# Five identity matmuls ahead of a bilinear-interaction kernel are dropped, and the bias of layer 1 moves to just ahead of layer 1

## The edit

The five matmuls of the identity are gone. The bias of layer 1, one matmul of 2 rows into 128x256, moves from behind turn 1 to behind the products of unit 24, ahead of layer 1 on the first tile.

```diff
-WARM = 5
...
-    steps = [("turn", 0), ("turn", 1), ("bias", 1)]
+    steps = [("turn", 0), ("turn", 1)]
...
         steps += [("tile", t) for t, after in enumerate(TILE_AFTER) if after == u]
+        steps += [("bias", 1)] * (LAYER1_AFTER[0] == u)
         steps += [("layer1", t) for t, after in enumerate(LAYER1_AFTER) if after == u]
...
             pe.wait_ge(ident_in, 16)
-            for _ in range(WARM):
-                nc.tensor.matmul(turn_ps[:, P:2 * P], ident_sb[:, :], ident_sb[:, :], start=True, stop=True)
```

## What the kernel has to compute

```python
e = stack([tbl_f[ids[:, f]] for f in range(32)], axis=1)        # 512 x 32 x 64
p, q = e[:, row_idx, :], e[:, col_idx, :]                       # 496 pairs i < j
z = einsum('bpe,fpe,bpf->bp', p, kernel, q)                     # kernel: 64 x 496 x 64
h = concatenate([z, dense_ctx], axis=1)                         # 512 x 512
h = maximum(h @ W_top1 + b_top1, 0)                             # 512 x 512
h = maximum(h @ W_top2 + b_top2, 0)                             # 512 x 256
y = h @ W_top3                                                  # 512 x 1
```

## Where the time went without the edit

| | us |
|---|---|
| time, median of 3 (range) | 69.54 (68.91 to 69.61) |
| span of the profiled execution, slowest core | 67.0 |
| spans of cores 0 to 3 | 55.6, 55.5, 55.1, 55.9 |
| spans of cores 4 to 7 | 64.2, 67.0, 64.3, 67.0 |
| PE busy in the slowest core | 45.8 |
| share of PE in the chain that ended last | 48% |
| share of "another core or an unknown queue" in it | 22% |

### Its profile

How to read it: one execution, slowest core, us unless ns; L and a number is a source line. 1 busy time by engine, 2 the same in 40 slices (tenths; PEclk the granted TensorE clock), 3 DMA queues, 4 the chain that set the end, 5 groups by cost and what they waited for, 6 DMA issues and landing times.

```text
span 67.0 us, 878 instructions; the slowest of 8 cores (55.1 to 67.0 us)
## 1 busy us (share of the span) xinstructions
PE 45.8 (68%) x224; PEld 27.6 (41%) x224; DVE 35.5 (53%) x72; ACT 30.1 (45%) x185; POOL 30.5 (46%) x49
## 2 busy tenths in 40 slices
PE   0039799910000000899799999999899999999960
PEld 0039357600000000964454445655446435865940
DVE  2791111010000002347879759999988998997330
ACT  5200111000000002536678998999980997958000
POOL 1387786877868300000003676133983538980000
PEclk9999999999999999999999999999999999999999
DMA  0576479889998999799999999782000000000000
GB/s 0 65 207 132 92 143 264 158 213 190 264 259 128 330 171 254 202 267 386 323 301 315 328 334 341 227 275 64 5 0 0 0 0 0 0 5 0 10 0 0
DMA packets 5155, 10.47 MB, mean 156 GB/s; under 512 B 1176, under 2 KB 1438, under 8 KB 5022
## 3 DMA queue, kind: packets, MB, share of 16 engines
q1 hardware_dynamic: 4638, 9.89, 53.1%
q0 software_dynamic: 512, 0.53, 4.3%
HBM read 10.41 MB, written 0.00 MB: 155 GB/s over the span
## 4 chain that ended last, share of the span: by engine, by line
PE 48%; another core or an unknown queue 22%; ACT 14%; issue 6%; DMA 5%; DVE 1%; SPq 1%
PE ring L415 30%; ACT prod L295 7%; ACT x_diag L288 5%; DMA ident_sb<-ident 5%; PE turn_ps L461 4%; PE turn_ps L375 4%; PE h_ps L430 2%; ACT x_nat L281 2%; PE ring L406 2%; PE ring L482 2%; PE turn_ps L382 2%; PE ring L455 1%; PE turn_ps L369 1%; PE ring L442 1%
## 5 line engine op out<-in xcount | busy, mean ns | idle before, releaser
L415 PE MATMUL ring<-k_sb,x_diag 128*128 128x512 f32 (+7 forms) x92 | 32.4, 489 | 0.0
L271 POOL TENSOR_TENSOR prod<-prod 128x64 f32<-128x64 f32 (+13 forms) x28 | 14.9, 536 | 23.0 <-DVE prod L328 21.7
L328 DVE TENSOR_TENSOR prod<-ring,x_nat 128x1024 f32<-128x1024 f32 (+7 forms) x23 | 19.5, 850 | 8.8 <-PE ring L415 8.4
L415 PEld LDWEIGHTS ring<-k_sb,x_diag 128*128 128x128 f32 x92 | 17.4, 214 | 9.9 <-issue 7.4
L288 ACT ACTIVATE x_diag<-turn_ps 64x128 f32<-64x128 f32 x28 | 7.6, 271 | 27.7 <-remote 15.0
L295 ACT ACTIVATE prod<-prod 128x64 f32<-128x64 f32 x70 | 16.8, 242 | 3.1 <-DVE prod L328 2.9
L261 POOL DMA_INDIRECT x_nat<-table,row_sb x16 | 15.3, 953 | 4.3 <-issue 4.0
L375 PE MATMUL turn_ps<-ident_sb,x_nat 128*128 128x128 f32 x12 | 3.8, 318 | 14.2 <-ACT x_nat L281 14.0
L295 ACT ACTIVATION_READ_ACCUMULATOR prod<-prod 128x1 f32 x70 | 13.1, 187 | 0.0
L313 DVE COPY x_diag<-turn_ps 64x128 f32<-64x128 f32 x4 | 1.2, 294 | 16.6 <-remote 11.4
L375 PEld LDWEIGHTS turn_ps<-ident_sb,x_nat 128*128 128x128 f32 x12 | 1.8, 150 | 17.4 <-ACT x_diag L288 16.5
(11 more groups left out here) (30 smaller groups left out, 17.9 us busy)
## 6 DMA issues: line engine op xcount, KB each, us to landing
k_sb<-kblocks SPq DMA_DIRECT2D x19, 256.0 KB, 4.1
k_sb<-kblocks SPq DMA_DIRECT2D x6, 512.0 KB, 7.5
w_sb<-w SPq DMA_DIRECT2D x1, 1024.0 KB
w_sb<-w SPq DMA_DIRECT2D x1, 512.0 KB
x_nat<-table,row_sb POOLq DMA_INDIRECT x16
ident_sb<-ident SPq DMA_DIRECT2D x1, 64.0 KB, 3.1
w_sb<-w SPq DMA_DIRECT2D x2, 32.0 KB
fold_sb<-fold SPq DMA_DIRECT2D x1, 32.0 KB
```

Of the source, the lines that this page charges most:

```text
L271: nc.gpsimd.tensor_tensor(prod[:, s, 0:half], prod[:, s, 0:half], prod[:, s, half:2 * half], ALU.add).then_inc(folds_done, 1)
L328: nc.vector.tensor_tensor(prod[:, s:s + 2 * n, :].rearrange("p (j g) e -> p j g e", j=2), ring[:, at:at + 2, 0:n * E].rearrange("p j (g e) ...
L415: last = nc.tensor.matmul(ring[:, at, 0:n * E], x_diag[:, 2 * k + par, :, :].rearrange("p h b -> p (h b)"), k_sb[:, s * E:(s + n) * E], st ...
```

## Timing with the edit

New time over old: 0.9897, so faster.

The changed kernel took 69.22 us, median of 20 runs (67.98 to 69.91), against 69.33 us for the kernel before (68.70 to 69.61, 20 runs in turn with it). The ratio is 0.9897, 95% interval 0.9861 to 0.9934: 1.0% faster. By all 20 and 20 runs the mean of the changed kernel is 0.11 us lower, with an interval of about -0.4 to +0.2 us worked out from the spread (standard deviations 0.25 us before, 0.53 changed): they show no clear gain, and a loss of 0.4 us lies outside.

A forecast was written before the change was run, and what follows sets the result against it. The prediction took one die's wait until about 26.4 us, then mostly TensorE to the end, as the bound. It summed 69.54 + 0.4 for the late bias - 0 for the early gain = 69.9 us, range 67.4 to 70.9.

The forecast's parts named there:

- the forecast loss of 0.4 us: Whole kernel: the bias adds 0.4 us between the last products and layer 1, and nothing is gained elsewhere.
- the starting time: Time of the kernel before from which the sum started: 69.54 us.
- What bounds the kernel: Slowest core: ACT and DVE wait for turn 3 until 26.41 us; from 26.4 us the chain is mostly TensorE.
- Dropping the identity matmuls gives nothing: Before turn 0: their 2.50 us fill idle TensorE time; the weight load still waits 0.23 us for gathered rows.
- The 0.7 us won early is swallowed: Before 13 us: moving the bias starts the first product some 0.7 us sooner, but the wait until 26.4 us absorbs it.
- the term that the sum put at 0: Ahead of the release at 26.4 us: the early gain takes 0 us off the time.
- The rival that was named: Release at 26.4 us not fixed: a core further ahead or less loaded is held less, about 67.5 us; faster by over 1%: 0.33.
- The bias costs 0.4 us at its new place: Between the last products and layer 1, where the chain is TensorE alone: the moved bias adds 0.4 us.
- The clock: Early TensorE: what identity matmuls do for the clock should not matter, as TensorE idles for 13 us afterwards.

## Afterwards

### Why the prediction was wrong

The prediction was 69.9 us (67.4 to 70.9), 0.5% slower, with "within 1%" likeliest. The time, 69.22, lies in the range, but the ratio, 0.9897, is on the faster side. By all runs the two kernels are 0.11 us apart, less than the spread can tell from nothing; the forecast loss of 0.4 us did not come. Of the 0.68 us between 69.9 and 69.22, 0.21 is the starting time alone (69.54 from three runs, 69.33 from twenty).

**The main cause of the outcome.** The cores of one die get signals late until about 26 us, and so set the time. The change puts 0.62 us of TensorE work on their path behind that wait, and they come out of it sooner: they start turn 8, where the steady part of the work begins, at 32.7 to 33.1 us in four slow cores of two profiles, against 33.5 in both slow cores of the kernel before. The two nearly cancel, so the medians of all runs are 69.33 and 69.22 us, and 69.23 and 69.02 in a second set. With 0.62 paid and 0.11 to 0.21 left over, the gain ahead of turn 8 is 0.7 to 0.8 us (0.62 plus these), uncertain by some 0.3. The cost is shown. The gain is measured, but only one profile of the kernel before stands against it, and neither the part of the change that makes it nor the way in which it does is shown (below).

**What bounds the kernel: right, and more than was said.** The prediction took as what matters the wait of one die's cores until about 26 us. With gathers 8 to 15 replaced by plain loads of fixed rows the kernel took 58.0 us instead of 69.0 (ratio 0.839, interval 0.829 to 0.848), and the late die was free at about 15 us instead of 26, about when the packets of the last remaining gathers moved (14.7 to 16.6 us). With the same eight loads issued by GpSimd, and SyncE waiting for each as before, it took 57.95, in one run. So the hold belongs to the looked-up gathers; whether to the look-up or to the scattered rows, no run tells, nor whether it is there when the execution isn't recorded. The prediction named no cause for it.

**Dropping the identity matmuls gives nothing: right for the first turn, open for the end.** They ended ahead of the first gather's rows. With them dropped alone the median was 68.78 against 69.00 us. The mean spans of the late die tell more; its second and fourth core are in the mean the later ones and set the time:

| kernel, set of runs | first and third core | second and fourth |
|---|---|---|
| before, 19 runs | 64.32 | 66.77 |
| identity matmuls dropped, 10 runs | 64.34 | 66.33 |
| bias moved, 10 runs | 65.05 | 67.23 |
| before, 11 runs | 64.44 | 66.96 |
| both (the change), 6 runs | 64.98 | 66.42 |
| both, the 20 runs of the first comparison | 64.81 | 66.90 |

Sets of 19 and 10 runs share a chip, and so do the two of 11 and 6. The first and third cores show the bias alone: 0.0 without the matmuls, +0.7 with the bias moved, +0.5 with both. The second and fourth show -0.4 without the matmuls and +0.5 with the bias moved, 0.2 less than its price, and -0.5 with both. These differences are uncertain by 0.3 to 0.5 us, as the spans of these cores differ by some 3 us from run to run (64.4 to 67.7 without the matmuls, 65.3 to 67.8 before). By the medians of the time each part alone gains some 0.2 us (69.00 to 68.78, and 69.46 where the bias's price would give 69.62), and both together 0.7 to 0.8. So both parts may have a share, and neither the shares nor whether they add up is settled.

**The 0.7 us won early is swallowed: the step that failed.** The prediction read the release as one event of the die, since two cores came free at 26.41 and 26.43 us, and so gave the time ahead of it no credit. It isn't one. In the changed kernel one slow core had turn 3 released at 21.16 us and turn 4 at 26.29, the other turn 3 at 25.72; in its second profile turn 3 came at 22.06 and turn 4 at 26.48. Signals come through one by one. All seven slow cores that had turn 3 by 25.8 us, in the profiles of the change and of each part alone, start turn 8 at 32.7 to 33.1, and the two that had it at 26.4 start it at 33.5. (One more, with the identity matmuls dropped alone, had turn 4 by 20.3 us and ended at 64.4, with the first and third cores.) So the term that the sum put at 0 for the time ahead of the release measured 0.7 to 0.8 us, against 0.62 for the bias. The rival that was named gave 2.0 us to a core that is further ahead or starts with less load on the die. The size was 0.7, and the reason stays open: being further ahead doesn't explain it alone, as the changed kernel's slowest core did turn 3 at 12.24 us, no sooner than the 12.23 of before, and still had it released 0.7 us earlier. The early gain itself was smaller than the 0.7 of the prediction: from turn 0 to the first product the slowest core took 2.91 us before, and both slow cores of the changed kernel 2.41.

**The bias costs 0.4 us at its new place: right place, wrong size.** It is on the chain in all four profiles that have it late, at 0.62 us, between the last products and layer 1. The estimate had halved its early 1.22 us to 0.6, and was then drawn down by the 0.24 us of a pair of layer 1. But layer 1's matmuls write 64 rows each and go two at a time, one on each half, with starts 0.01 us apart and 0.38 us for each record; 0.24 us a pair is the pace of two side by side. The bias writes all 128 rows and has no partner. Half of 1.22 was the better row, and a better one still stood in the trace of before: on core 6 the bias, at the same early place, took 0.69 us from its first start to its last end, as it does late.

```profile
8.51 0.69 PE L422 MATMUL h_ps<-b_sb,halves_sb 2*128 2x256 f32 x2
```

From turn 8 to the output copy takes 31.7 us with the bias early (before, and with the matmuls dropped alone) and 32.2 to 32.3 with it late.

**The clock.** The prediction spoke of a slower clock early on. The durations show two speeds: the bias took 1.22 us at 8.56 us and takes 0.62 at 59.12, and a turn takes 0.45 us right behind the idle stretch (26.28) and 0.30 later (32.77). The granted clock doesn't show them: it is 1.00 (of 2.4 GHz) in the slowest core of both kernels throughout. That what the identity matmuls do for the clock doesn't matter was right for the time: before, with them, the same turns of the slow core took 0.45 and 0.30 us. But they do something. On core 6 of the kernel before, which ran them from 4.30 us and then two turns, the bias was already fast at 8.51 us (0.69), and the granted clock fell to 0.50 (1.2 GHz) by 12 us and stayed there until 27. A mean granted clock below 0.9 stands in 17 of 160 spans of late-die cores with the matmuls and in none of 144 without. Core 6 ended at 64.3 us all the same, and core 4, at 1.00, at 64.2.

### What to carry to other kernels

When one die is 10 us later than the other with the same program, look for what is held there before pricing instructions: here eight look-ups fewer gave 11 us (with a wrong output, as plain loads of fixed rows stood in for them), while the whole change moved the medians by 0.1 to 0.2. Work moved out of an idle stretch onto the busy chain is paid in full at its new place (1.22 us where it was, 0.62 us on the chain). And two cores that resume at the same moment are no proof of a single release: look at each step's signal in all cores of the die first.

### What the runs showed of the hardware

- While looked-up gathers run on all eight cores, the cores of one die get signals from TensorE to ScalarE and VectorE late, by up to 13.6 us, though those of the other die, with the same work, get them at once (turn 3 copied at 12.81 us on core 0 before, at 26.41 on core 5). It was die 1 in some sets of runs and die 0 in others. The hold ends about when the gathers' packets do: at 25.5 to 26.5 us with sixteen gathers, whose last packets move at 25.0 to 27.8 on those cores, and with eight turn 3 is copied by 14.3 to 15.3 us, with last packets at 14.7 to 16.6. SyncE, which waits for the gathers themselves, is not held: its loads are issued until 31.05 us on core 5 and 31.61 on core 0.
- In that stretch the held cores' traces also hold fewer records of semaphore updates: 19 between 12 and 22 us on core 5 of before, 274 on core 0 (942 and 1367 in all). Whether the signals themselves crowd, or the profiler's own records do, is open; every execution here was recorded, so no run could tell them apart. The Trainium skill, NOTIFIC — the notification-queue block, 7.1 Overflow, says that this block's internal pipeline holds back its producers rather than lose a record, and that a nonzero stall count would mean that it had throttled an engine. No run here read that count. In this trace records are missing all the same, 425 on core 5 against core 0, and no run tells where they were lost.
- Within the held die the second and fourth core are later than the first and third by 1.4 to 2.5 us in the mean of every set with sixteen gathers. The trace shows where it comes from: signals reach the first and third sooner, so in the kernel before they do turn 6 at 26.82 and 26.50 us, while the second and fourth do turn 4 at 26.98 and 26.99. No run tells why.
